# Triple gate over 16 images: five gate products of an image on GpSimd, three third folds, pooling 25 half tiles ahead

## What was changed

Steps 1, 5, 15, 19 and 23 of every image but the last take another way: ScalarE copies the gates from PSUM to a buffer in SBUF, `gates_sb`, and GpSimd multiplies and adds, VectorE does nothing there. Three in place of six tiles of a swept image are folded a third time. LEAD goes from 26 to 25. The pools of the next image are loaded straight into the convolution's inputs, in three DMAs at a later step, and the buffers `pools` and `row_mask` move into others. The gates of the first 16 pixel rows of each half go from SBUF to SBUF in six DMAs, beside the way through DRAM, and some steps of the chain of gates move.

```diff
-    LEAD = 26
+    LEAD = 25
-    STACK, STACK_OLD, STACK_NEW = after_turn(6), after_turn(7), after_turn(8)
-    LEAVE_S, FIRST_S = after_turn(4), {t + (7 if part == LOW else 5): part for t, part in TURN.items()}
+    STACK, STACK_OLD, STACK_NEW = after_turn(6), after_turn(7), after_turn(7)
+    LEAVE_S = {t + (6 if part == LOW else 4): part for t, part in TURN.items()}
+    FIRST_S = {t + (7 if part == LOW else 5): part for t, part in TURN.items()}
-    POOLS = range(10, 13)
-    H_CONV = {13 + n: range(2 * n, 2 * n + 2) for n in range(TAPS)}
+    POOLS_BACK, POOLS = min(S_MAX) + 1, range(12, 15)
+    H_CONV = {15 + n: range(2 * TAPS * n // 6, 2 * TAPS * (n + 1) // 6) for n in range(6)}
+    ON_POOL = (1, 5, 15, 19, 23)
-        pools = sb("pools", [P, 3, C])
+        gates_sb = sb("gates_sb", [P, TPX])
-        row_mask = sb("row_mask", [P, MASK_AT + P])
+        row_mask = gates_sb[:, 0:MASK_AT + P]
+        pools = normed[:, 1, 1, 0:3 * C].rearrange("p (a c) -> p a c", c=C)
...
         def third(i):
-            return i % 2 == 1
+            return i % 4 == 3
...
+            def pools_back(n):
+                for a, z in enumerate(z_pools):
+                    sp.dma_start(z, kept[n][:, a]).then_inc(pools_in, 16)
             def leave_gate_s(m, part):
                 sp.wait_ge(ws_split, (half_count(m, part) + 1) * SPLIT)
+                new = pix[SROW:KROWS, 0, :].rearrange("a (r w) -> a r w", w=W)
+                for b in range(2):
+                    for a in range(PARTS):
+                        sp.dma_start(new[a:a + 1, :, b * W // 2:(b + 1) * W // 2],
+                                     ws_parts[b * H // 2:b * H // 2 + GROWS, a, C // 2:]).then_inc(s_first, 16)
...
             def spread_gate_s(m, g):
-                if g % PICKS == 0:
+                if g % PICKS:
+                    rows = pix[SROW:KROWS, g % 2, :].rearrange("a (r w) -> a r w", w=W)
+                    gate_s = via_s[g * GROWS:(g + 1) * GROWS].rearrange("r a w -> a r w")
+                    sp.dma_start(rows, gate_s).then_inc(s_rows[g % 2], 16)
+                else:
                     sp.wait_ge(s_left, 32 * (half_count(m, g // PICKS) + 1))
...
             def step(j, here, after, first=False, last=False):
-                if not last:
-                    sp.wait_ge(z_scaled, (j + 1) * 3)
-                    sp.dma_start(pools[:, :, :], kept[after]).then_inc(pools_in, 16)
                 for s in range(UNITS):
+                    if s == POOLS_BACK and not last:
+                        sp.wait_ge(ws_conv, half_count(j, LOW) + 1)
+                        pools_back(after)
...
             def add_x(j, s, last=False):
                 r, f = divmod(s, 2)
-                pool.wait_ge(gated, unit(j, r, f) + 1)
-                pool.tensor_tensor(image[:, r, f, :], image[:, r, f, :], scaled_unit(s, last), ALU.add
-                                   ).then_inc(added, 1)
+                if on_pool(s, last):
+                    pool.wait_ge(gates_out, pool_units(j, s) + 1)
+                    pool.wait_ge(scaled_ready, unit(j, r, f) + 1)
+                    pool.tensor_tensor(gates_sb[:, :], gates_sb[:, :], scaled[:, f, :], ALU.mult
+                                       ).then_inc(pool_gated, 1)
+                    pool.wait_ge(pool_gated, pool_units(j, s) + 1)
+                else:
+                    pool.wait_ge(gated, dve_units(j, s, last) + 1)
+                product = gates_sb[:, :] if on_pool(s, last) else scaled_unit(s, last)
+                pool.tensor_tensor(image[:, r, f, :], image[:, r, f, :], product, ALU.add).then_inc(added, 1)
...
             def scale(j, r, f, first=False, last=False):
+                elif not (first and before < 0) and on_pool(before % UNITS, last and before >= 0):
+                    i, b = (j, before) if before >= 0 else (j - 1, before + UNITS)
+                    act.wait_ge(pool_gated, pool_units(i, b) + 1)
...
+            def gates_to_sbuf(j, s, first=False):
+                act.wait_ge(gates_ready, unit(j, s // 2, s % 2) + 1)
+                if not (first and s == ON_POOL[0]):
+                    i = ON_POOL.index(s)
+                    act.wait_ge(added, unit(j, 0, ON_POOL[i - 1]) + 1 if i else unit(j - 1, 0, ON_POOL[-1]) + 1)
+                act.activation(gates_sb[:, :], gates_ps[:, s % 2, :], ACT.Identity).then_inc(gates_out, 1)
...
             def steps(j, fill=False, first=False, last=False):          # ScalarE
                         scale(j, s // HALVES, s % HALVES, first, last)
+                        if on_pool(s, last):
+                            gates_to_sbuf(j, s, first)
...
             def steps(j, fill=False, first=False, last=False):          # VectorE
-                    if not fill:
+                    if not fill and not on_pool(s, last):
                         gate_unit(j, s // HALVES, s % HALVES, last)
```

More of the change, by code:

```diff
@@ L144, in triple_gate_kernel @@
         wsum = wmax
+        row_mask = gates_sb[:, 0:MASK_AT + P]
+        pools = normed[:, 1, 1, 0:3 * C].rearrange("p (a c) -> p a c", c=C)
+        z_pools = (z_h[:, 1, PAD:PAD + C], z_h[:, 0, PAD:PAD + C], z_w[:, 1, PAD:PAD + C])
         squares = a_row[:, :, :].rearrange("p a (u t f) -> p (a u) t f", t=TILES, f=HALVES)
@@ L221, in triple_gate_kernel @@
         w_stacked = sem("w_stacked")
+        s_first = sem("s_first")
         s_rows = [sem("s_rows0"), sem("s_rows1")]
@@ L225, in triple_gate_kernel @@
         gated = sem("gated")
+        gates_out = sem("gates_out")
+        pool_gated = sem("pool_gated")
         added = sem("added")
@@ L255, in dve_adds, with on_pool, pool_units, dve_units @@
             return sum(d < s for d in DVE_ADDS)
+        def on_pool(s, last):
+            return s in ON_POOL and not last
+        def pool_units(j, s, last=False):
+            return j * len(ON_POOL) + (0 if last else sum(p < s for p in ON_POOL))
+        def dve_units(j, s, last=False):
+            return j * (UNITS - len(ON_POOL)) + s - (0 if last else sum(p < s for p in ON_POOL))
         def gate_image(j, part):
             return j if part == LOW else j + 1
+        def rows_sent(m, g):
+            sent = [1 if i % PICKS == 0 else 2 for i in range(g % 2, GROUPS, 2)]
+            return m * sum(sent) + sum(sent[:g // 2 + 1])
         def half_count(m, part):
@@ L269, in third @@
         def third(i):
-            return i % 2 == 1
+            return i % 4 == 3
         def thirds(n, i):
-            return n * (len(FOLDED) // 2) + i // 2
+            return n * (len(FOLDED) // 4) + i // 4
         OUT_ROWS = {UP: slice(0, H // 2), LOW: slice(H // 2, H)}
@@ L307, in _ @@
                     sp.dma_start(image[:, k], x_t[n, k]).then_inc(loaded[k], 16)
+            def pools_back(n):
+                for a, z in enumerate(z_pools):
+                    sp.dma_start(z, kept[n][:, a]).then_inc(pools_in, 16)
             sp.wait_ge(pools_kept, 16 * N)
             sp.wait_ge(h_added, N + 1)
-            sp.dma_start(pools[:, :, :], kept[N - 1]).then_inc(pools_in, 16)
-            sp.wait_ge(consts, CONSTS)
+            sp.wait_ge(consts, IDENTS)
+            pools_back(N - 1)
             def leave_gate_s(m, part):
                 sp.wait_ge(ws_split, (half_count(m, part) + 1) * SPLIT)
+                new = pix[SROW:KROWS, 0, :].rearrange("a (r w) -> a r w", w=W)
[3 more added lines that the diff above has]
+                                     ws_parts[b * H // 2:b * H // 2 + GROWS, a, C // 2:]).then_inc(s_first, 16)
                 for b in range(2):
                     sp.dma_start(via_s[OUT_ROWS[part], :, b * W // 2:(b + 1) * W // 2],
-                                  ws_parts[b * H // 2:(b + 1) * H // 2, :, C // 2:]).then_inc(s_left, 16)
+                                 ws_parts[b * H // 2:(b + 1) * H // 2, :, C // 2:]).then_inc(s_left, 16)
             def spread_gate_s(m, g):
-                if g % PICKS == 0:
+                if g % PICKS:
[3 more added lines that the diff above has]
+                else:
                     sp.wait_ge(s_left, 32 * (half_count(m, g // PICKS) + 1))
-                rows = pix[SROW:KROWS, g % 2, :].rearrange("a (r w) -> a r w", w=W)
-                gate_s = via_s[g * GROWS:(g + 1) * GROWS].rearrange("r a w -> a r w")
-                sp.dma_start(rows, gate_s).then_inc(s_rows[g % 2], 16)
                 skip = ROWS if g == 0 else 0
@@ L389, in make_mask @@
             def make_mask():
-                pool.memset(row_mask[:, :], 1.0).then_inc(masked, 1)
+                pool.memset(row_mask, 1.0).then_inc(masked, 1)
                 pool.wait_ge(masked, 1)
-                pool.affine_select(out=row_mask[:, :], in_=row_mask[:, :], compare_op=ALU.is_ge, fill=0.0,
+                pool.affine_select(out=row_mask, in_=row_mask, compare_op=ALU.is_ge, fill=0.0,
                                    base=SLICES * MASK_AT, pattern=[[-SLICES, MASK_AT + P]], channel_multiplier=1
@@ L490, in normalise_pool @@
```

(37 more changed lines are left out.)

## What the kernel has to compute

```python
def _zpool(z):
    return jnp.stack([z.max(axis=1), z.mean(axis=1)], axis=1)
def _gate(z, w, b):
    return jax.nn.sigmoid(_conv7(_zpool(z), w, b))       # a 7x7 convolution, 2 channels to 1

mean = x.mean(axis=(0, 2, 3), keepdims=True)
var = x.var(axis=(0, 2, 3), keepdims=True)
x_norm = (x - mean) * jax.lax.rsqrt(var + EPS) * bn_w + bn_b
x1 = jnp.transpose(x_norm, (0, 2, 1, 3))                  # pooled over H
o1 = jnp.transpose(_gate(x1, wH, bH) * x1, (0, 2, 1, 3))
x2 = jnp.transpose(x_norm, (0, 3, 2, 1))                  # pooled over W
o2 = jnp.transpose(_gate(x2, wW, bW) * x2, (0, 3, 2, 1))
o3 = _gate(x_norm, wS, bS) * x_norm                       # pooled over C
return x + gamma * (o1 + o2 + o3) / 3.0
```

## Baseline

| | |
|---|---|
| time, median of 3 runs | 2627.83 us (2627.7 to 2628.35) |
| profiled execution, its own time / span | 2630.57 / 2628.8 us |
| busy: DVE, POOL, ACT, PE | 96%, 81%, 77%, 77% |
| DMA | 810.74 MB, mean 308 GB/s |
| chain that ended last | POOL 50%, issue 27%, DVE 11%, PE 7% |
| ACT idle ahead of `scaled` L658 | 342.5 us, released by POOL L516 |
| POOL idle ahead of `image` L516 | 410.4 us, released by DVE L840 |

### One profiled run, no edit

One profiled execution on the slowest core, in us unless ns is written; L12 is line 12 of the kernel. 1 busy time (PEld: TensorE's weight loads), 2 busy tenths in 40 slices (PEclk: granted clock), 3 DMA queues, 4 the chain that ended last, 5 costly groups with the idle time before them and its releaser, 6 DMA issues.

```text
span 2628.8 us, 57077 instructions
## 1 busy us (share of the span) xinstructions
PE 2024.1 (77%) x20056; PEld 1401.4 (53%) x20056; DVE 2516.9 (96%) x1822; ACT 2029.5 (77%) x2463; POOL 2121.0 (81%) x1260
## 2 busy tenths in 40 slices
PE   6788788788776777777777776777777777777774
PEld 5688688788776444444444444444444444444441
DVE  6899999999998999999999999999999999999997
ACT  6788888888887677777777777777777777777774
POOL 8999999999997477777777777777777777777776
PEclk9889888889887766667676667776677676677765
DMA  9999999989980299999999999999999999999985
GB/s 334 409 389 358 355 325 353 355 319 359 350 312 12 73 303 317 308 319 312 315 311 309 317 312 318 315 311 317 318 315 313 306 319 319 314 312 312 319 286 212
DMA packets 250029, 810.74 MB, mean 308 GB/s; under 512 B 47866, under 2 KB 53284, under 8 KB 249892
## 3 DMA queue, kind: packets, MB, share of 16 engines
q1 hardware_dynamic: 246488, 802.33, 86.9%
q10 hardware_dynamic: 3404, 6.30, 0.6%
HBM read 532.19 MB, written 276.34 MB: 308 GB/s over the span
## 4 chain that ended last, share of the span: by engine, by line
POOL 50%; issue 27%; DVE 11%; PE 7%; ACT 2%; DMA 1%; POOLq 1%; DVEq 0%; ACTq 0%; SPq 0%
POOL image L516 25%; POOL scaled L472 16%; DVE scaled L840 5%; POOL cmax_b L475 5%; PE conv_ps L971 4%; DVE cmax_b L823 3%; DVE wmax L813 2%; PE turn_ps L874 1%; PE csum_ps L962 1%; PE gates_ps L1082 1%; POOL z_h L492 1%; DMA image<-in_x 1%; POOL gate_ws L507 1%; POOL ws_parts L504 1%; DMA out<-image 1%
## 5 line engine op out<-in xcount | busy, mean ns | idle before, releaser
L516 POOL TENSOR_TENSOR image<-image,scaled 128x1024 f32<-128x1024 f32 x499 | 1177.4, 2362 | 410.4 <-DVE scaled L840 410.4
L658 ACT ACTIVATE scaled<-image,small 128x1024 f32<-128x1024 f32 x502 | 622.5, 1240 | 342.5 <-POOL image L516 341.5
L605 ACT ACTIVATE normed<-image,small 128x1024 f32<-128x1024 f32 x512 | 628.8, 1230 | 38.3 <-DVE cmax_b L823 15.4
L564 ACT ACTIVATE normed<-image,small 128x1024 f32<-128x1024 f32 x512 | 589.3, 1151 | 75.6 <-issue 15.5
L840 DVE TENSOR_TENSOR scaled<-gates_ps,scaled 128x1024 f32<-128x1024 f32 x502 | 601.9, 1199 | 16.1 <-PE gates_ps L1082 7.8
L823 DVE TRANSPOSE_TENSOR_REDUCE cmax_b<-normed 128x64 f32<-128x2048 f32 x256 | 588.8, 2300 | 0.0
L739 DVE SCALAR_TENSOR_TENSOR gates_ps<-image,small,gates_ps 128x1024 f32<-128x1024 f32 x480 | 587.3, 1281 | 0.0
L813 DVE TENSOR_REDUCE wmax<-normed 128x16 f32<-128x2048 f32 x256 | 579.9, 2265 | 3.1 <-ACT normed L605 3.0
L962 PE MATMUL csum_ps<-normed,mean_strip 128*32 128x128 f32 x8192 | 426.2, 344 | 115.0 <-ACT normed L605 111.8
L874 PE MATMUL conv_ps<-ident,image 128*128 128x128 f32 x4096 | 486.7, 281 | 26.1 <-ACT pools L580 14.7
L1082 PE MATMUL gates_ps<-pix,gw_stack 54*128 54x512 bf16 (+2 forms) x1024 | 417.8, 500 | 105.4 <-DVE scaled L840 89.8
(11 more groups left out here) (110 smaller groups left out, 1508.0 us busy)
## 6 DMA issues: line engine op xcount, KB each, us to landing
image<-in_x SPq DMA_DIRECT2D x256, 1024.0 KB, 7.4
out<-image SPq DMA_DIRECT2D x512, 512.0 KB, 4.4
image<-in_x SPq DMA_DIRECT2D x480, 512.0 KB, 4.9
kept_pools<-pools ACTq DMA_DIRECT2D x16, 384.0 KB, 3.2
pools<-kept_pools SPq DMA_DIRECT2D x16, 384.0 KB, 5.5
pix<-via_s SPq DMA_DIRECT2D x240, 12.0 KB
bands<-via_lines SPq DMA_DIRECT2D x1, 2688.0 KB, 12.4
via_s<-ws_parts SPq DMA_DIRECT2D x64, 24.0 KB, 3.3
```

The lines of the kernel that those rows point to most:

```text
L516: pool.tensor_tensor(image[:, r, f, :], image[:, r, f, :], scaled_unit(s, last), ALU.add).then_inc(added, 1)
L564: act.activation(square_junk, image[:, k, f, :], ACT.Square, bias=col(SHIFT, f), accum_out=squares[:, n, k, f:f + 1]).then_inc(squared, 1)
L605: act.activation(normed[:, k % 2, f, :], image[:, k, f, :], ACT.Identity, scale=col(A, f), bias=col(D, f)).then_inc(normed_ready, 1)
L658: act.activation(scaled_unit(s, last), image[:, r, f, :], ACT.Identity, scale=col(A3, f), bias=col(D3, f)).then_inc(scaled_ready, 1)
```

## A guess before measuring

The prediction took VectorE to bound sweep 2 and GpSimd sweep 1. It summed 66 us (4.4 us over 15 images) and 16 us to 82 us less, 2546 us, with a range of 2515 to 2600 us.

## On the chip

Run time went up by 1.0%.

| | before | after |
|---|---|---|
| time, median of 4 runs each | 2628.09 us | 2655.16 us (2652.13 to 2657.51) |
| ratio, 95% interval | | 1.0102 (1.0084 to 1.0119) |
| profiled execution, span | 2628.8 us | 2650.3 us |
| first half tile normalised (start of sweep 2) | 835.7 us | 826.8 us |
| an image in sweep 2, from the starts of its stores | 109.5 us | 111.8 us |

The change made the kernel slower by 1.0%. Sweep 1 became 9 us shorter. Sweep 2 lost that and 27 us more: VectorE does 5 us less for an image, and stands idle 7.3 us more. (An image's busy time is the busy share of 1408 to 2408 us times the length of an image, idle the rest.)

A forecast was written before the change was run, and what follows sets the result against it.

The forecast's parts named there:

- VectorE sets the pace, and five products less are 6.0 us less an image: Sweep 2: VectorE, busy 598 of 600 us, loses five gate products of 1.2 us; an image goes from 108.8 to 102.8 us.
- I take 1.6 us off for both: Sweep 2: allowance for the DMA rate and the later gate chain, leaving 4.4 us an image, 66 us over 15 images.
- the DMA engines' share of 0.93: Sweep 2: DMA engines busy 0.93 of the time at 314 GB/s before the change, 0.98 expected at 102.8 us an image.
- the 332 GB/s that it reckoned with: Sweep 2: the DMA rate needed to move an image's 34 MB in 102.8 us, at a busy share of 0.98.
- GpSimd will catch up in its idle time: Sweep 2: GpSimd falls behind by one operation at a product step, but has 232 us of idle time to catch up.
- Sweep 1 gains 16 us: Sweep 1, limited by GpSimd: three third folds less save an estimated 1 us for each of 16 images.
- The way to the other side: DMAs near full rate and GpSimd late stall VectorE some 9 us an image, ending at about 2657 us; slower had 0.08.

## Afterwards

### Why the prediction was wrong

The forecast was 2546 us, with a range of 2515 to 2600 us and a chance of 0.88 for faster; the kernel went from 2628.1 to 2655.2 us, ratio 1.0102 (1.0084 to 1.0119).

**Main cause.** The change adds six small DMAs from SBUF to SBUF for each half image, and with them SyncE's queue, which issues most DMAs, falls behind. SyncE issues in program order every store, every reload and every load of pixel rows. Each of the six takes it 0.59 us to issue, all six 3.7 us and more at one point, twice for an image. With the first rows sent through DRAM again, and the gates of a half leaving at the same step as in the change, the kernel took 2604.6 us: the six DMAs cost about 51 us, 3.4 us for each of 15 images. VectorE's wait for gates fell with them from 34.2 to 4.5 us of 1000, which is 3.3 us an image. Leaving two steps earlier as well gave 2600.5 us. With no product on GpSimd the six DMAs and the later step together cost 43 us, 2660.3 against 2617.1 us. That it is their issue and not their transfer is read from the traces: TensorE waited 1.5 us of 1000 for the six themselves, and 135.6 us for the rows issued behind them.

The other half of the mechanism is that the queue hardly catches up. At each step it waits for the store of the step before, 456 of 1000 us against 257 before. While it is late, two of its stores are 6.6 us apart (median of 195 pairs, from the start times), and two steps of the kernel before took 6.8 us. With that wait moved a step back, the changed kernel took 2617.8 us. The Trainium skill (DMA: Bandwidth & Descriptors, "Anatomy of one DMA") puts every wait on a semaphore on the issuing sequencer, not on the DMA engines; the traces agree, as whatever stood behind a wait for a store in SyncE's program left late.

**VectorE sets the pace, and five products less are 6.0 us less an image.** The mechanism held, the size nearly: VectorE's busy time went from 109.1 us an image before to 103.8 us in the 2600.5 us kernel, which keeps the products and leaves out the six DMAs. That is 5.3 us and not 6.0. Instructions overlap at their ends: behind a product listed with 1.2 us the next instruction starts after 1.11 to 1.13 us, which makes 5.6 us of five. The last 0.3 us are not explained.

**"I take 1.6 us off for both", the DMA rate and the later chain of gates.** This is the step that failed. VectorE's idle time grew by 7.3 us an image, from 0.4 to 7.7, so that an image takes 2.3 us more (109.5 to 111.8) and not 4.4 less. The prediction named the DMA engines' share of 0.93 as the risk, but 319 GB/s was reached once the six DMAs were gone, more than the 309 of the changed kernel. Whether the 332 GB/s that it reckoned with can be reached, no run shows. It priced SyncE's issues at nothing. A count by averages would not have warned it either: 12 issues of 0.59 us are 7 us an image, and SyncE waited 294 of 1000 us for additions in the kernel before, 32 us an image. What counts is that the six stand at one point of the queue, are longer together than a step (3.4 us), and are followed by waits that leave little to catch up with. The other 3.7 us, half of the growth, are not due to the six: in the 2600.5 us kernel VectorE is still idle 4.1 us an image, 3.6 of it waiting for ScalarE (25.5 and 7.8 us of 1000).

**GpSimd will catch up in its idle time.** This step missed too. It is true over an image, as GpSimd is busy 844 of 1000 us after the change, and false within a few steps. With all products on VectorE and the rows through DRAM, VectorE waited for ScalarE's normalised tiles 1.5 us of 1000; with the five on GpSimd 25.5 us, nearly all of it in the five steps of the products. ScalarE's program is in order: on the way to the next normalised tile it has to scale a half tile whose buffer GpSimd may still hold, and to copy gates, 1.0 us each time. Its waits for GpSimd's additions were not longer in total (144 against 209 us of 1000), but the longest grew from 1.4 to 2.4 us. VectorE, with a product less to do in that step, is there sooner and finds the tile not ready. This last chain is read from the traces; how much each of its parts costs was not tested. So the products, from which 5.3 us times 15, some 80 us, could be hoped, gave 17 us without the six DMAs.

**Sweep 1 gains 16 us.** It gained 9. VectorE's waits for GpSimd's folds did not vanish: they fell from 31 to 21 us of 480.

**The way to the other side** was priced at 2657 us, by full DMAs and a late GpSimd: "the first pixel gates of each half and the reloads come late", and VectorE idle some 9 us an image. The first gates did come late and VectorE was idle 7.7 us, but that 2657 is so near to the measured 2655.2 us is in part luck. The reloads were not late (ScalarE waited for them 2.2 us of 1000). The late gates had neither of the two causes given, as 2660.3 us with no product on GpSimd and 319 GB/s in the 2600.5 us kernel show. The way that did happen was given 0.08 with another cause.

**The lead of 25 and the pools in three loads** showed no cost: the kernel with these, the third folds and no more took 2617.1 us, 9.4 us under the one before, about what sweep 1 gained.

Not tried: the six DMAs from another engine's queue, and other places for the five products. So it stays open whether the direct way is worth anything once its issues cost nothing. Why the changed kernel with its reloads a step later (2617.8 us) is not as fast as the 2600.5 us one is shown only in part: the later reloads (31.1 us of ScalarE's waits in 1000) and the six DMAs (SyncE 3.8 us late at step 12) are both in it.

### What to carry to other kernels

A queue that issues DMAs works in order, as an engine does. Before adding small DMAs to shorten one path, count what their issues take at that point of the queue, what is queued behind them, and how fast the queue catches up when a wait for a landing stands in each step. The average is not enough: here the queue had 32 us an image to spare, 7 us of issues were added, and the kernel lost 51 us. A copy that lands sooner by itself can delay everything queued behind it. And when work is moved off the limiting engine to one that has idle time on average, follow the in-order engine between them for the few steps around it: here moving five products took 5.3 us an image off VectorE and brought 1.1 us.

### What the runs showed of the hardware

- In the changed kernel, issuing a small DMA of 16 rows of 128 bytes from SBUF to SBUF took SyncE 0.59 us (0.575 to 1.54), and one of 24 KB from SBUF to DRAM 0.60 us, against about 0.35 us for a store or reload of 512 KB (medians). What a DMA costs its issuer did not follow its bytes.
- A store of 512 KB landed in 4.4 us (median) before the change, and in 5.4 us after it at a lower rate (309 against 314 GB/s). With the reload moved one step later in the kernel before, it landed in 3.7 us. The time to landing followed how stores and reloads were spaced, not only the bytes moved.
- The share of time in which the DMA engines were busy was 0.94 at 319 GB/s in the 2600.5 us kernel and 0.88 at 315 GB/s in the changed kernel with the reload of two steps back. The share by itself was no measure of how near the rate was to its ceiling.
